# Summing the softmax denominators of a cross-attention layer: two VectorE adds replaced by products with ones on TensorE

**Profiler page.** One profiled execution on the slowest core, in us unless ns is written; L12 is line 12 of the kernel. 1 busy time (PEld: TensorE's weight loads), 2 busy tenths in 40 slices (PEclk: granted clock), 3 DMA queues, 4 the chain that ended last, 5 costly groups with the idle time before them and its releaser, 6 DMA issues. The chain is left out here.

```text
span 374.9 us, 5852 instructions; the slowest of 8 cores (370.2 to 374.9 us)
## 1 busy us (share of the span) xinstructions
PE 327.4 (87%) x2276; PEld 231.8 (62%) x2276; DVE 276.1 (74%) x319; ACT 192.1 (51%) x368; POOL 182.3 (49%) x92
## 2 busy tenths in 40 slices
PE   4879899999799998896997897797797889969986
PEld 3779799999798864463563453364354456546655
DVE  2388973058389879889889989979989985922473
ACT  3384844167111576375465366367358347835620
POOL 2000702105001189487387568548648628985940
PEclk9989999999899999898798899989999889979999
DMA  7998899972900000400400300400250000230023
GB/s 174 237 303 212 193 243 247 259 193 70 231 12 0 2 0 4 106 3 1 110 0 2 108 2 0 109 2 0 74 148 3 0 0 3 71 99 2 0 87 139
DMA packets 18027, 32.29 MB, mean 86 GB/s; under 512 B 2256, under 2 KB 11984, under 8 KB 18000
## 3 DMA queue, kind: packets, MB, share of 16 engines
q1 hardware_dynamic: 18000, 31.92, 32.6%
HBM read 23.82 MB, written 3.15 MB: 72 GB/s over the span
## 5 line engine op out<-in xcount | busy, mean ns | idle before, releaser
L563 ACT ACTIVATE probs<-bank 128x512 f32<-128x512 f32 (+1 forms) x208 | 111.8, 599 | 78.6 <-PE bank L945 78.1
L682 DVE TENSOR_REDUCE part_max<-first 128x1 f32<-128x804 f32 x128 | 122.9, 983 | 20.8 <-PE first L932 19.7
L430 POOL TENSOR_TENSOR run_sum<-run_sum,probs 128x1024 f32<-128x1024 f32 x40 | 101.2, 2530 | 27.9 <-ACT probs L563 24.2
L932 PE MATMUL first<-k_stack,q_stack 96*128 96x402 f32 x256 | 77.1, 384 | 28.0 <-DVE part_max L682 25.8
L945 PE MATMUL bank<-q_stack,k_stack 128*128 128x512 f32 (+1 forms) x208 | 84.3, 445 | 0.5 <-ACT probs L563 0.3
L430 POOL TENSOR_TENSOR run_sum<-probs 128x1024 f32<-128x1024 f32 x24 | 58.6, 2440 | 45.3 <-ACT probs L563 33.4
L932 PEld LDWEIGHTS first<-k_stack,q_stack 96*128 96x128 f32 x256 | 47.2, 203 | 51.3 <-DVE part_max L682 41.2
L959 PE MATMUL bank<-probs,values 128*32 128x256 f32 (+1 forms) x832 | 60.2, 402 | 0.0
L945 PEld LDWEIGHTS bank<-q_stack,k_stack 128*128 128x128 f32 (+1 forms) x208 | 37.2, 197 | 26.1 <-issue 16.0
L399 POOL TENSOR_TENSOR values<-v_parts 128x256 f32<-128x256 f32 (+1 forms) x13 | 9.6, 736 | 64.1 <-ACT v_parts L502 64.1
L959 PEld LDWEIGHTS bank<-probs,values 128*32 128x32 f32 (+1 forms) x832 | 21.5, 111 | 27.8 <-ACT probs L563 11.9
(11 more groups left out here) (82 smaller groups left out, 337.3 us busy)
## 6 DMA issues: line engine op xcount, KB each, us to landing
k_stack<-keys SPq DMA_DIRECT2D x24, 201.0 KB, 4.0
wq_raw<-in_wq SPq DMA_DIRECT2D x7, 512.0 KB, 10.4
ctx_raw<-in_ctxT SPq DMA_DIRECT2D x16, 192.0 KB, 8.0
q_stack<-q_scr SPq DMA_DIRECT2D x24, 128.0 KB, 3.2
wo_raw<-in_wo SPq DMA_DIRECT2D x5, 512.0 KB, 4.6
wq_raw<-in_wkv SPq DMA_DIRECT2D x8, 256.0 KB, 5.3
ctx_raw<-in_ctxT SPq DMA_DIRECT2D x16, 128.0 KB, 5.3
q_scr<-queries SPq DMA_DIRECT2D x4, 512.0 KB, 8.2
```

The lines of the kernel that those rows point to most:

```text
L430: nc.gpsimd.tensor_tensor(run_sum[:, j, :], probs[:, run[0], :] if i == 1 else run_sum[:, j, :], probs[:, run[i], :], ALU.add).then_inc(ad ...
L563: nc.scalar.activation(probs[0:rows, t, h * BANK:(h + 1) * BANK], second[j % NSB][0:rows, :], ACT.Exp, scale=SCALE).then_inc(exp_done, 1)
L682: nc.vector.tensor_reduce(part_max[:, u, half:half + 1], first[:, 2 * half:2 * half + 2, 0:CH], AX.XY, ALU.max).then_inc(first_read, 1)
L932: last = nc.tensor.matmul(first[:, c, 0:CH], q_stack[n % NS][0:S3, u * P:(u + 1) * P], k_stack[n % NS][0:S3, c * CH:(c + 1) * CH], start=T ...
```

**Starting point.**

- time, median of 3 runs: 374.67 us (374.12 to 379.18)
- the profiled execution's span (slowest core; others 370.2 to 374.3 us): 374.9 us
- TensorE matmuls busy: 327.4 us, 87%
- VectorE busy: 276.1 us, 74%
- ScalarE busy: 192.1 us, 51%
- GpSimd busy: 182.3 us, 49%
- mean granted clock of TensorE, slowest core: 0.943
- attention, slots of the 8 groups: about 145 to 350 us of the span

**Computes.**

```python
B, Q, T, H = 4, 512, 1601, 1024       # batches, queries, keys, width
NH, NKV, HD = 32, 8, 32               # query heads, key heads, head size
lin = lambda x, W, A, B: x @ W + 2.0 * (x @ A @ B)
q = lin(x, Wq, Aq, Bq)                # (4, 512, 32 heads, 32)
k = lin(ctx, Wk, Ak, Bk)              # (4, 1601, 8 heads, 32), each used by 4 query heads
v = lin(ctx, Wv, Av, Bv)
scores = einsum('bhqd,bhtd->bhqt', q, k) / sqrt(HD)
attn = softmax(scores, axis=-1)
context = einsum('bhqt,bhtd->bhqd', attn, v)
out = x + lin(context, Wo, Ao, Bo)
```

**Modification.** VectorE's two adds go, with their semaphores. GpSimd adds three runs of three tiles each (6 adds a group where it had 7). Tiles 0, 10, 11 and 12 go into the product with ones as they are, so that a group has 7 blocks of 4 matmuls where it had 3. The blocks stand at slots 9, 12, 13 and 15.

```diff
-RUNS = ((1, 2, 4, 5), (6, 7, 8), (9, 10, 11, 12))
+RUNS = ((1, 2, 3), (4, 5, 6), (7, 8, 9))
+SINGLES = (0, 10, 11, 12)
-SHORT, PARTNER = 0, 3
-TAIL_SLOTS = (9, 10)
-LONG_SLOTS = (12, NT)
-BLOCKS = {12: (1,), NT + 2: (0, 2)}
+BLOCKS = {9: ((None, 0), (0, None)), 12: ((1, None),), NT: ((None, 10), (None, 11), (None, 12)), NT + 2: ((2, None),)}
...
-                    elif t == SHORT:
-                        act.wait_ge(tail_added, n * HALVES)
                     else:
-                        act.wait_ge(run_added, n * HALVES)
+                        act.wait_ge(denom_done, (n - 1) * NB + SINGLE_BLOCK[t] + 1)
...
-            def add_tail(n, h):
-                columns = slice(h * BANK, (h + 1) * BANK)
-                dve.wait_ge(exp_done, exps(n, max(SHORT, PARTNER)))
-                dve.wait_ge(context_done, n * NT + PARTNER + 1)
-                nc.vector.tensor_tensor(probs[0:TL, PARTNER, columns], probs[0:TL, PARTNER, columns],
-                                        probs[0:TL, SHORT, columns], ALU.add).then_inc(tail_added, 1)
-
-            def add_to_run(n, h):
-                columns = slice(h * BANK, (h + 1) * BANK)
-                dve.wait_ge(tail_added, n * HALVES + h + 1)
-                dve.wait_ge(added, n * ADDS + ADDED_AT[RUNS[0][-1]])
-                nc.vector.tensor_tensor(run_sum[:, 0, columns], run_sum[:, 0, columns], probs[:, PARTNER, columns],
-                                        ALU.add).then_inc(run_added, 1)
...
-            def denominators(n, run):
-                pe.wait_ge(*((run_added, (n + 1) * HALVES) if run == 0 else (added, n * ADDS + ADDED_AT[RUNS[run][-1]])))
+            def denominators(n, block):
+                run, tile = block
+                if run is None:
+                    pe.wait_ge(exp_done, exps(n, tile))
+                    source, rows = probs[:, tile], rows_of(KEY_ORDER[tile])
+                else:
+                    pe.wait_ge(added, n * ADDS + ADDED_AT[RUNS[run][-1]])
+                    source, rows = run_sum[:, run], P
                 for h in range(GH):
-                    last = nc.tensor.matmul(denom_ps[h * HD:(h + 1) * HD, :], ones[:, :], run_sum[:, run, h * QN:(h + 1) * QN],
-                                            start=False, stop=run == BLOCK_ORDER[-1], skip_group_check=True)
+                    last = nc.tensor.matmul(denom_ps[h * HD:(h + 1) * HD, :], ones[0:rows, :],
+                                            source[0:rows, h * QN:(h + 1) * QN], start=False,
+                                            stop=block == BLOCK_ORDER[-1], skip_group_check=True)
                 last.then_inc(denom_done, 1)
```

More of the change, by code:

```diff
@@ L68 @@
 assert NT + len(EXTRA_PAIRS) == PAIRS
-RUNS = ((1, 2, 4, 5), (6, 7, 8), (9, 10, 11, 12))
+RUNS = ((1, 2, 3), (4, 5, 6), (7, 8, 9))
+SINGLES = (0, 10, 11, 12)
 ADDS = sum(len(r) - 1 for r in RUNS)
 ADDED_AT = {t: sum(len(x) - 1 for x in RUNS[:j]) + max(i, 1) for j, r in enumerate(RUNS) for i, t in enumerate(r)}
-SHORT, PARTNER = 0, 3
-TAIL_SLOTS = (9, 10)
-LONG_SLOTS = (12, NT)
 CONTEXTS = {4: (0, 1, 2), 6: (3, 4), 8: (5, 6), 10: (7, 8), 12: (9, 10), NT: (11, 12)}
-BLOCKS = {12: (1,), NT + 2: (0, 2)}
-BLOCK_ORDER = [run for at in sorted(BLOCKS) for run in BLOCKS[at]]
+BLOCKS = {9: ((None, 0), (0, None)), 12: ((1, None),), NT: ((None, 10), (None, 11), (None, 12)), NT + 2: ((2, None),)}
+BLOCK_ORDER = [block for at in sorted(BLOCKS) for block in BLOCKS[at]]
+RUN_BLOCK = {run: i for i, (run, _) in enumerate(BLOCK_ORDER) if run is not None}
+SINGLE_BLOCK = {tile: i for i, (_, tile) in enumerate(BLOCK_ORDER) if tile is not None}
 NB = len(BLOCK_ORDER)
 assert [t for at in sorted(CONTEXTS) for t in CONTEXTS[at]] == list(range(NT))
-assert sorted([*ADDED_AT, SHORT, PARTNER]) == list(range(NT)) and sorted(BLOCK_ORDER) == list(range(len(RUNS)))
+assert sorted([*ADDED_AT, *SINGLES]) == list(range(NT)) and sorted(SINGLE_BLOCK) == sorted(SINGLES)
+assert sorted(RUN_BLOCK) == list(range(len(RUNS)))
 COPY_SLOT = 2
@@ L246, in build @@
         second_ready, exp_done = sem("second_ready"), sem("exp_done")
-        added, tail_added, run_added = sem("added"), sem("tail_added"), sem("run_added")
+        added = sem("added")
         denom_done, recip_done = sem("denom_done"), sem("recip_done")
@@ L423, in add_run @@
                 if n >= 1:
-                    pool.wait_ge(denom_done, (n - 1) * NB + BLOCK_ORDER.index(j) + 1)
+                    pool.wait_ge(denom_done, (n - 1) * NB + RUN_BLOCK[j] + 1)
                 for i in range(1, len(run)):
@@ L777, in _ @@
                 for t in range(NT):
[L778 to L784, removed]
                     if n >= 1 and t in RECIP_SLOTS:
@@ L795, in _ @@
                             wo_low(j)
-            for h, at in enumerate(LONG_SLOTS):
-                if at >= NT:
-                    add_to_run(NKV - 1, h)
             for i in range(len(RECIP_SLOTS)):
@@ L1028, in _ @@
                 o_product(u, O_TILES)
-            batch(NKV - 1, NT + 2)
+            for at in sorted(at for at in {*CONTEXTS, *BLOCKS} if at > NT):
+                batch(NKV - 1, at)
             def o_lora(u):
```

**Estimate beforehand.** VectorE was taken to set the attention's pace, TensorE after the change. Waits net of blocks, clock, earlier groups, last group and end: 374.7 - 10 - 3 - 3 + 1.4 - 1.5 = 358.6 us; predicted 358.5, range 351 to 367.

**After the run.** Faster: a run takes 9.7% less time than it did.

The changed kernel takes 339.97 us (median of 5 runs, four of 339.57 to 340.13 and one of 369.45) against 375.04 us before (median of 5 runs, 374.12 to 379.18): ratio 0.9028, 95% interval 0.8973 to 0.9082. It is faster by 35 us, about 10%.

What follows compares the result with a forecast made beforehand.

Steps and rivals of the forecast that it cites:

- That VectorE's adds stop TensorE: Attention, 190 to 315 us: TensorE waits 19.7 us in 14 stops for maxima, where VectorE holds adds between two maxima.
- That TensorE paces next: Attention: without 55.2 us of adds, 6.9 us a group, VectorE keeps some 20 us a group, so TensorE sets the pace.
- The waits: TensorE's waiting in the attention: of 19.7 us in 125 us some 17 go; groups before 190 us give another 3.
- The added blocks: TensorE in the attention: four more blocks a group at 0.35 us each, 1.4 us a group, 11 us in all.
- The clock: TensorE's clock in the attention, at 0.50 after a stop: with fewer stops 3 us come back.
- The adds take nearly twice a maximum's time: VectorE's adds in the attention: 1816 and 1642 ns each against a maximum's 983 ns.
- The end: End of the attention: the last add no longer stands before the last product with ones, about -1.5 us.
- The way to the other side: Attention, slot 13: stops move to ScalarE's exponentials behind three blocks in a row, blocks cost what waits gave, about 376 us.

**Why the prediction was right in its direction and wrong in its size.**

The main cause of the 35 us: 22 of VectorE's 32 adds in the attention began while GpSimd was adding and took until GpSimd's add had ended, 1.5 to 2.9 us instead of 0.7. They held up maxima and with them TensorE's next scores (16 of TensorE's 21 waits for maxima, 19.5 of 25.8 us), and TensorE's clock fell to 1.2 GHz after the stops. What shows it: with four such adds a group put into the changed kernel, on a tile that nobody reads, the time was 362.2 us with two of them under GpSimd's adds (1870 ns each), and 341.2 us with all four in GpSimd's pause (816 and 693 ns), against 340.0 us with none. So two such adds a group are worth 21 us; the large ones, eight of which also waited in the old kernel, met no GpSimd add in these runs. And with VectorE's adds in the old kernel untouched, but GpSimd's cut to 32 columns, the time fell from 375.4 to 331.3 us. A smaller part of the gain, 6.3 us of TensorE's waiting, stood behind VectorE's multiplication by the reciprocals, which waited for GpSimd in the same way. It stayed when the adds alone were left out and is gone in the changed kernel; whether by GpSimd's fewer adds or by the added blocks, no run separates.

The prediction was 358.5 us, 351 to 367, that is 16 us of gain. Point by point:

- That VectorE's adds stop TensorE: right. The adds left out alone gave 335.1 us, with blocks and slots as before. Why they are long was not seen (below).
- That TensorE paces next: right. It is busy 201.49 of 201.64 us of the attention, and a group takes 24.2 us (five groups between the context copies at 153.27 and 274.27 us) where it took 29.6 (159.77 to 307.65 us).
- The waits, 17 us in 125 us of the attention and 3 before that: too small. TensorE's idle time in the attention went from 31.2 to 0.15 us. Of it 25.9 us stood before the first scores, nearly all waiting for the maxima (19.7 between 190 and 315 us and 6.1 before, where 3 were guessed), and 4.7 us before the products with ones, 3.1 waiting for GpSimd's adds and 1.6 for VectorE's last one. Idle time read over the whole attention, 236.20 - 205.05, would have given 31. The attention is also longer than the 145 to 350 us of the table: by the exponentials and the context copies it is 127 to 363 us.
- The added blocks, 11 us: 14.1 us of TensorE's time (201.49 against 187.41 us for the same clock of 1.00 without them), 0.44 us a block. The prediction's 0.35 us was 16.7 us divided by 48, but that row has 8 x 3 = 24 blocks (192 records, 8 to a block), which gives 0.70 us a block and 22 us for 32, too much: three blocks in a row take 1.48 us in the changed kernel. So 11 came nearer than the right division would have, by luck. Against the kernel with the adds out and no added blocks, which was idle 9.3 us, the changed kernel's attention is only 4.9 us longer.
- The clock, 3 us: this is the step that failed most. The matmuls of the kernel before were busy 205.05 us at a mean clock of 0.93; the same matmuls, without VectorE's adds, 187.41 us at 1.00. That is 17.6 us. The windows of the kernel before said as much: 0.93 over 236 us is 16.5 us of lost full speed. The prediction had seen the low clock (0.50 at 245 us, some 3 us after a stop) and then put down a small number without adding it up.
- The three together: -31.0 - 17.6 + 14.1 = -34.5 us, against 34.6 us measured between the two attention stretches. This sum has to close, since a stretch is busy time plus idle time; what the kernel with the adds out measures is the split between clock and blocks.
- "The adds take nearly twice a maximum's time" was read as the size of their work. It was mostly waiting for GpSimd. The two lengths of the page told it: 65x512 took 1816 ns and 128x512 took 1642 ns, the same columns in both, and an add at rest 0.68 us.
- The end, -1.5 us for the last add: right. Before, TensorE waited 1.63 us for it ahead of the last products with ones (362.01 us in the timeline); now it does not wait. It is part of the 31.2 us.

```profile
PE bank L967 <- DVE run_sum L711: 1.6, 1, 1.6
```

- The way to the other side, TensorE stopping for ScalarE at three blocks in a row: it did not come. TensorE's matmuls are idle 0.15 us in the whole attention of the changed kernel, whatever for.

The prediction weighed VectorE's work of a group against TensorE's, and that weighing does not hold here. With only two 65x512 adds a group put into the changed kernel, under GpSimd's adds, VectorE was busy 159.78 of 222.98 us of the attention and the kernel still took 361.8 us, 22 us more than without them. What counts is how long a single instruction stands before a maximum that TensorE needs, with two pairs of banks between them.

The clock: in single microseconds of the kernel before it is 1.00 or 0.50, with values between where it changes, and around 203 us it fell after two stops close together, of 1.28 and 1.33 us, with TensorE busy 0.03, 1.00, 0.41 and 0.26 of the four microseconds from 199 us. The Trainium skill, "TensorE: Matmul & The Clock Gate", Part 1, says that the low clock is the default state and activity releases it, with 1.2 and 2.4 GHz as the gate's two states. The trace agrees: 0.50 for six microseconds in which TensorE was busy throughout, and then 1.00. That the stops cause the fall and not the other way round is shown by the runs in so far as the clock is back at 0.99 to 1.00 in the three kernels in which the adds are away or GpSimd's are short, and in the one with the adds in GpSimd's pause; how far a stop of given length lowers it was not tried.

**What to carry to other kernels.**

Read an instruction's length against its shape before you price it: where a smaller shape takes longer, or the same shape takes 0.7 us here and 1.9 us there, the rest is waiting for another engine, and moving the instruction may be worth as much as removing it (341.2 against 340.0 us here). When TensorE stops often, add up its idle time over the whole stage, and take one minus its mean clock times the stage's length as an estimate of a second term; here the two were 31 and 17 us. Work added to TensorE in a stage with idle time can cost less than its length: here 14.1 us of blocks, with two GpSimd adds less a group, made the attention 4.9 us longer.

**What was not expected of the hardware.**

- A VectorE add with two SBUF inputs that starts during a GpSimd add ends 0.55 or 0.56 us after it, with 65 rows (201.78 against 201.23 us) and with 128 (212.24 against 211.68 us, an add of 2.87 us). It takes 0.68 us with GpSimd at rest or its adds cut to 32 columns. The profile counts the wait as VectorE's busy time. The maxima out of PSUM stay at 0.98 us.
- Half of the adds put into the changed kernel cost as much as all of them (361.8 and 362.2 us): the other half fell into GpSimd's pause, at 681 ns each.
- The clock fell after short stops: the two waits of TensorE before it did at 203 us were 1.28 and 1.33 us long. It then stood at 0.50 for six microseconds.
